# Batch inputs loaded in two transfers with a signal each, and the order of work laid out anew

**Trace summary.** One profiled execution on the slowest core, in us unless ns is written; L12 is line 12 of the kernel. 1 busy time (PEld: TensorE's weight loads), 2 busy tenths in 40 slices (PEclk: granted clock), 3 DMA queues, 4 the chain that ended last, 5 costly groups with the idle time before them and its releaser, 6 DMA issues.

```text
span 313.8 us, 6434 instructions
## 1 busy us (share of the span) xinstructions
PE 294.8 (94%) x2628; PEld 200.5 (64%) x2628; DVE 178.3 (57%) x328; ACT 122.7 (39%) x249; POOL 76.0 (24%) x104
## 2 busy tenths in 40 slices
PE   7799999999998999999999898999999999999993
PEld 3588844864776556565675464776566667876682
DVE  0569979779146777545857618843872136324431
ACT  2245251320553465175354574368127613122110
POOL 5002488301520533040010034040012111530013
PEclk9899999999999999999999999999999999999999
DMA  7999500100000000000000011012002201220001
GB/s 266 343 398 428 222 1 0 3 2 1 2 2 2 0 3 2 0 2 2 2 0 2 2 37 65 16 57 69 0 17 70 69 17 67 69 83 2 0 3 48
DMA packets 9707, 18.61 MB, mean 59 GB/s; under 512 B 2766, under 2 KB 6351, under 8 KB 9296
## 3 DMA queue, kind: packets, MB, share of 16 engines
q1 hardware_dynamic: 7088, 13.84, 11.6%
q0 software_dynamic: 1408, 3.15, 3.3%
q10 hardware_dynamic: 1184, 1.23, 1.3%
HBM read 15.33 MB, written 3.29 MB: 59 GB/s over the span
## 4 chain that ended last, share of the span: by engine, by line
PE 76%; DVE 8%; ACT 4%; issue 3%; DMA 3%; POOL 3%; SPq 1%; POOLq 0%; DVEq 0%
PE wide L1064 68%; PE wide L1100 3%; ACT probs L733 3%; DMA near<-in_near 3%; DVE mx L924 2%; PE wide L1268 2%; POOL token_at L603 2%; DVE mx L919 2%; PE wide L1395 2%; SPq L529 1%; DVE home L888 1%; PE wide L1219 1%; POOL rstd L595 1%; PE wide L1374 1%; ACT near L748 0%
## 5 line engine op out<-in xcount | busy, mean ns | idle before, releaser
L733 ACT ACTIVATE probs<-wide 128x1024 f32<-128x1024 f32 x56 | 54.6, 1024 | 26.6 <-PE wide L1064 26.6
L924 DVE TENSOR_REDUCE mx<-wide 128x4 f32<-128x1024 f32 x32 | 37.7, 1218 | 12.3 <-PE wide L1064 12.1
L1064 PE MATMUL wide<-qkv,TVL 128*128 128x512 f32 (+1 forms) x128 | 43.4, 488 | 0.4 <-DVE mx L919 0.3
L1064 PE MATMUL wide<-w_up,home 128*128 x128 | 40.2, 456 | 0.9 <-issue 0.7
L1064 PE MATMUL wide<-home,near 32*128 32x256 f32 (+2 forms) x528 | 39.6, 372 | 1.5 <-ACT home L767 0.8
L919 DVE TENSOR_REDUCE mx<-wide 128x4 f32<-128x1024 f32 (+1 forms) x24 | 28.2, 1218 | 18.2 <-PE wide L1064 18.2
L1064 PEld LDWEIGHTS wide<-qkv,TVL 128*128 128x128 f32 x128 | 23.5, 190 | 14.6 <-issue 13.0
L1064 PE MATMUL wide<-near,home 32*128 32x512 f32 (+1 forms) x256 | 31.0, 569 | 0.5 <-ACT near L710 0.4
L1064 PEld LDWEIGHTS wide<-home,near 32*128 32x128 f32 (+1 forms) x528 | 23.4, 185 | 12.6 <-issue 4.5
L1064 PEld LDWEIGHTS wide<-w_up,home 128*128 128x128 f32 x128 | 23.1, 190 | 11.8 <-issue 2.1
L629 POOL TENSOR_SCALAR_AFFINE_SELECT probs<-probs 128x512 f32<-128x512 f32 (+1 forms) x24 | 19.3, 814 | 46.5 <-ACT probs L733 46.5
(11 more groups left out here) (154 smaller groups left out, 417.6 us busy)
## 6 DMA issues: line engine op xcount, KB each, us to landing
w_up<-in_up SPq DMA_DIRECT2D x2, 1380.0 KB, 16.9
near<-in_near SPq DMA_DIRECT2D x4, 384.0 KB, 7.1
qkv<-in_qkv SPq DMA_DIRECT2D x2, 768.0 KB, 13.2
w_down<-in_down SPq DMA_DIRECT2D x1, 1536.0 KB, 22.2
X<-in_x SPq DMA_DIRECT2D x4, 256.0 KB, 11.8
x_rows<-X SPq DMA_DIRECT2D x4, 256.0 KB, 2.4
x_rows<-home SPq DMA_DIRECT2D x4, 256.0 KB, 2.1
norm_w<-in_norm_w SPq DMA_DIRECT2D x1, 512.0 KB, 9.5
```

The costliest lines, as they stand in the source:

```text
L733: act.activation(probs[slot][:], wide[place[scores, b, u // 2][u % 2 * 2] // 2][:], ACT.Exp).then_inc(done[name].sem, 1)
L924: dve.tensor_reduce(mx[:, b, n, 2 * hf:2 * hf + 2, 2 * ip:2 * ip + 2], wide[place["p1c", b, u // 2][u % 2 * 2] // 2][:].rearrange("p (j h ...
L1064: return nc.tensor.matmul(out, lhsT, rhs, start=start, stop=stop, skip_group_check=True, **kw)
```

**Starting point.**

| | before |
|---|---|
| median of 3 executions | 316.2 us (315.53 to 316.65) |
| the profiled execution, its own time | 315.53 us |
| its span in the trace | 313.8 us |
| PE (TensorE matmul) busy | 294.8 us, 94% |
| DVE (VectorE) busy | 178.3 us, 57% |
| ACT (ScalarE) busy | 122.7 us, 39% |
| POOL (GpSimd) busy | 76.0 us, 24% |
| PE's share of the chain that ended last | 76% |

**Task.**

```python
# layer 0: gated memory (memory: 256 rows of width 128 per batch)
memory_proj = memory @ W_mem.T
attn = softmax(x @ memory_proj.T / sqrt(256))
context = attn @ memory_proj
gate = sigmoid(concat(x, context) @ W_gate.T + b_gate)
x = rms_norm(x + gate * context, norm_w)
# layer 1: vm picks expert "v" or "l" of each token
q, k, v = split(where(vm, n(x) @ v_qkv, n(x) @ l_qkv)); q, k = rotary(q, k)
c = causal_attention(q, k, v)
x = x + where(vm, c @ v_dense, c @ l_dense)
x = x + cross_attention(n(x) @ cq_w, memory @ ckv_w) @ cdense_w
x = x + where(vm, mlp_v(n(x)), mlp_l(n(x)))
```

**Modification.** Each batch's `near` transfer is split in two: x transposed (256 KB) with the signal `in_loaded`, and the memory rows (128 KB) with a new signal `mem_loaded`, for which `am` now waits. On SyncE's queue, x transposed and `memT` of batches 1 to 3 move ahead; x of batch 0 and the memory rows of batches 1 to 3 follow; the norm weights, mask and positions come behind these. Bytes and arithmetic stay. Ranks and assumed landing times are changed, so the order of pieces on every engine is made anew.

```diff
-START = {"first": (-35.8, 12.7, 0.4, -48.6), "qkv": (-24.0, ...), "self": (-90.2, ...), "cross": (-22.6, ...), "mlp": (51.5, 70.9, 23.1, -65.9)}
-WANTED = {..., "ones": 84.7, ..., "trig": 165.1, ..., "turns": 72.2, ...}
+START = {"first": (-34.5, 13.4, -0.3, -50.2), "qkv": (-13.6, ...), "self": (-88.9, ...), "cross": (-22.0, ...), "mlp": (53.5, 70.9, 23.1, -76.3)}
+WANTED = {..., "ones": 76.7, ..., "trig": 188.6, ..., "turns": 73.1, ...}
-SOONER = {..., "hT.out0": 9.0, "cctxT": 24.0, "hT": 25.0, "pT": 69.0, "splitc": 74.0, "qT": -82.0, "turn": 292.0}
+SOONER = {..., "hT.out0": 19.0, "cctxT": 4.0, "hT": 8.0, "pT": 100.0, "splitc": 102.0, "qT": -104.0, "turn": 282.0, "cctx.out": -8.0, "s0.norm": 17.0}
-LOADED = {"in": (5.0, 8.0, 11.0, 15.0), "x": (10.0, 17.0, 21.0, 22.0), ...}
+LOADED = {"in": (4.6, 6.0, 8.0, 11.0), "x": (13.0, 18.0, 21.0, 22.0), ...}
...
-            load(near[0][:, 0:3 * S], t["near"][0], in_loaded[0])
+            load(near[0][:, 0:2 * S], t["near"][0, :, 0:2 * S], in_loaded[0])
+            load(near[1][:, 0:2 * S], t["near"][1, :, 0:2 * S], in_loaded[1])
             load(w_gate_mem, t["w_gate"][:, DC:2 * DC], gate_loaded)
-            load(near[1][:, 0:3 * S], t["near"][1], in_loaded[1])
+            load(memT[:, 1], t["memT"][1], memT_loaded[1])
+            load(near[2][:, 0:2 * S], t["near"][2, :, 0:2 * S], in_loaded[2])
+            load(near[0][:, 2 * S:3 * S], t["near"][0, :, 2 * S:3 * S], mem_loaded[0])
+            load(memT[:, 2], t["memT"][2], memT_loaded[2])
             load(w_gateT[:], t["w_gate"][:, 0:DC], gate_loaded)
             load(w_memT[:], t["w_memT"], gate_loaded)
-            load(memT[:, 1], t["memT"][1], memT_loaded[1])
+            load(near[3][:, 0:2 * S], t["near"][3, :, 0:2 * S], in_loaded[3])
+            load(memT[:, 3], t["memT"][3], memT_loaded[3])
             load(X[:, 0], t["x"][0], x_loaded[0])
-            load(near[2][:, 0:3 * S], t["near"][2], in_loaded[2])
-            load(memT[:, 2], t["memT"][2], memT_loaded[2])
+            for b in range(1, BATCH):
+                load(near[b][:, 2 * S:3 * S], t["near"][b, :, 2 * S:3 * S], mem_loaded[b])
             load(norm_w[:], t["norm_w"].partition_broadcast(P), norm_loaded)
             load(maski, t["mask"].partition_broadcast(P), mask_loaded)
             load(posi, t["pos"].partition_broadcast(P), pos_loaded)
-            load(near[3][:, 0:3 * S], t["near"][3], in_loaded[3])
-            load(memT[:, 3], t["memT"][3], memT_loaded[3])
             load(X[:, 1], t["x"][1], x_loaded[1])
...
             def am(b, _):
+                wait(mem_loaded[b], 0, 16)
                 wait(done["pT.out"], b)
```

More of the change, by code:

```diff
@@ L98 @@
 LANDS = {"gather": 2.8, "ids": 8.0, "rows": 4.0, "store.norm": 3.1}
-START = {"first": (-35.8, 12.7, 0.4, -48.6), "qkv": (-24.0, -40.8, 90.2, 271.0), "self": (-90.2, -6.3, 28.9, 12.5), "cross": (-22.6, -33.7, 16.5, 28.1), "mlp": (51.5, 70.9, 23.1, -65.9)}
-WANTED = {"product": 144.2, "bias": 63.1, "ones": 84.7, "masks": 212.9, "positions": 99.0, "trig": 165.1, "parts": 308.2, "experts": 0, "rank": 153.2, "turns": 72.2, "ids": 33.2, "rows": 161.1}
-SOONER = {"p2s": 6.0, "p1c": 6.0, "hT.out0": 9.0, "unheadc": -13.0, "cctxT.out": -15.0, "nmc": 16.0, "k.out": -17.0, "p1s": -22.0, "cctxT": 24.0, "hT": 25.0, "qk": -35.0, "v.out": -35.0, "nT.out": -38.0, "silu": 39.0, "nT": -44.0, "gate.add": 45.0, "pvs": 46.0, "am": -47.0, "cdense": 49.0, "tanh": -65.0, "sels": 67.0, "pT": 69.0, "ckv": 70.0, "splitc": 74.0, "miT": 75.0, "cdense.out": 76.0, "nms.out": 80.0, "qT": -82.0, "up": 89.0, "unheads": 92.0, "down": 95.0, "norm1": 110.0, "dense": -121.0, "cv.out": -155.0, "turn": 292.0}
+START = {"first": (-34.5, 13.4, -0.3, -50.2), "qkv": (-13.6, -40.8, 90.2, 271.0), "self": (-88.9, -6.3, 28.9, 12.5), "cross": (-22.0, -33.7, 16.5, 28.1), "mlp": (53.5, 70.9, 23.1, -76.3)}
+WANTED = {"product": 144.2, "bias": 63.1, "ones": 76.7, "masks": 212.9, "positions": 99.0, "trig": 188.6, "parts": 308.2, "experts": 0, "rank": 153.2, "turns": 73.1, "ids": 33.2, "rows": 161.1}
+SOONER = {"p2s": 6.0, "p1c": 6.0, "hT.out0": 19.0, "unheadc": -13.0, "cctxT.out": -15.0, "nmc": 16.0, "k.out": -17.0, "p1s": -22.0, "cctxT": 4.0, "hT": 8.0, "qk": -35.0, "v.out": -35.0, "nT.out": -38.0, "silu": 39.0, "nT": -44.0, "gate.add": 45.0, "pvs": 46.0, "am": -47.0, "cdense": 49.0, "tanh": -65.0, "sels": 67.0, "pT": 100.0, "ckv": 70.0, "splitc": 102.0, "miT": 75.0, "cdense.out": 76.0, "nms.out": 80.0, "qT": -104.0, "up": 89.0, "unheads": 92.0, "down": 95.0, "norm1": 110.0, "dense": -121.0, "cv.out": -155.0, "turn": 282.0, "cctx.out": -8.0, "s0.norm": 17.0}
 PULL = 0.005
@@ L108 @@
 CHANGE = 0.2
-LOADED = {"in": (5.0, 8.0, 11.0, 15.0), "x": (10.0, 17.0, 21.0, 22.0), "bias": 8.5, "sorting": 8.5, "mask": 14.0, "gate": 9.0, "qkv": 20.0, "late": 25.0, "mlp": 36.0}
+LOADED = {"in": (4.6, 6.0, 8.0, 11.0), "x": (13.0, 18.0, 21.0, 22.0), "bias": 8.5, "sorting": 8.5, "mask": 14.0, "gate": 9.0, "qkv": 20.0, "late": 25.0, "mlp": 36.0}
 def plan():
@@ L480, in build @@
         dense_loaded, up_loaded, down_loaded = Signal("dense_loaded"), Signal("up_loaded"), Signal("down_loaded")
-        in_loaded, memT_loaded, x_loaded = ([Signal(f"{n}_loaded{b}") for b in range(BATCH)] for n in ("in", "memT", "x"))
+        in_loaded, mem_loaded, memT_loaded, x_loaded = ([Signal(f"{n}_loaded{b}") for b in range(BATCH)] for n in ("in", "mem", "memT", "x"))
         mask_rows_loaded, sorting_loaded, ids_loaded = Signal("mask_rows_loaded"), Signal("sorting_loaded"), Signal("ids_loaded")
```

**Outcome.** The kernel now needs 1.0% more time.

| | before | after |
|---|---|---|
| median of 9 executions each | 316.25 us (315.53 to 317.06) | 319.87 us (318.10 to 323.87) |
| median of the executions that the ratio uses | 316.25 us | 319.72 us |
| ratio after / before, 95% interval | | 1.010 (1.0084 to 1.0117) |
| the profiled execution, its own time | 315.53 us | 320.17 us |
| its span in the trace | 313.8 us | 318.4 us |

What follows compares the result with a forecast made beforehand. TensorE was taken to bound the kernel, busy 294.8 of 313.8 us. Waits and slow matmuls summed to 3.5 us, less about 1 us leaves 2.6, so 313.6 us was predicted, range 311.5 to 316.1.

Steps and rivals of the forecast that it cites:

- it has slack until the gate at 19 us: Early TensorE work: the product of gate weights comes later, behind more bytes, but was claimed to have slack; no loss priced.
- that y and scores of batches 1 and 2 would simply fill the gaps: TensorE's first 15 us: it should find y and s0 of batches 1 and 2 in two gaps, 0.58 and 1.33 us.
- the place of the gain: TensorE's first 15 us: waits for landings go and the clock does not fall, 3.5 us in all.
- where it would be given back: From 40 to 60 us VectorE is busy, so TensorE arriving earlier may wait there; about 1 us taken off.
- the prediction's sum: First 15 us of TensorE: 0.58 + 1.33 of waits and 0.92 + 0.43 + 0.26 of slow matmuls, 3.5 us.
- The term that was too large: TensorE's early waits for memT of batch 1 and inputs of batch 2 would go, 0.58 + 1.33 us.
- the other term of the sum: After the batch 2 gap, y, transposes and next scores would no longer run slow: 0.92 + 0.43 + 0.26 us.
- The named danger: Between 30 and 60 us the new order makes TensorE wait for VectorE's norms; kernel ends near 317.5 us.
- that rival: Norm waits between 30 and 60 us and worse later stages, near 317.5 us; slower by over 0.3% given 0.10.

**Why the prediction was wrong.**

The prediction was 313.6 us, 2.6 us faster; the kernel became about 3.5 us slower, 319.72 against 316.25 us (ratio 1.010).

**The main cause.** The change put x and memory of the batches ahead of the gate weights on the queue, so the last gate transfer landed at about 13.3 us instead of 8.95. It stood ninth instead of fifth: it was issued at 4.70 us instead of 2.65, and then took 8.55 us instead of 6.3. The small product of gate weights still stood ahead of the scores of batch 1 in TensorE's list, and it waited for all three gate transfers: 3.03 us of idle TensorE, and slow matmuls behind it. The second part is the new order. It put batch 3 into the front, ahead of the first gate, and left TensorE waiting 2.0 us inside the front and 2.2 us for VectorE just ahead of the first qkv matmul: 1.26 us for the norms of batch 0, and 0.95 us that ends with VectorE's masked copy of their transposes. Let the product wait only for the weights that it reads, and the changed kernel takes 317.54 us; put back the old order alone, and it takes 318.50; do both, and it takes 314.67 us. So with the loads of the change, the wait costs 2.2 us in the new order and 3.8 in the old one. The order costs 1.2 us beside the wait and 2.9 once the wait is gone. Either way the wait is the larger part.

**The step that failed: "it has slack until the gate at 19 us".** The prediction saw that the gate weights come later and looked at who needs the product's result. That is not where the product waits. TensorE runs its list in order: while the product waited until 13.38 us, the scores of batch 1 stood behind it and ran at 15.22 us, although with the product freed those scores ran at 10.88 us without a wait. The slack of a result is no slack for the instruction that makes it. The Trainium skill, page "TensorE: Matmul & The Clock Gate", section "Step-by-step: what each phase is for", says that matmuls stay in program order and that only weight loads are pulled ahead. The trace agrees, by the 10.88 us with the product freed against 15.22 us.

**The second failed step: that y and scores of batches 1 and 2 would simply fill the gaps.** The prediction did not ask what the new order puts ahead of ready work. It put y of batch 3, which lands at about 13.3 us, there, and all gates behind all four attention fronts. With the product freed, this order still waited 1.41 us for that landing. One number decides about half of the order's cost: with the assumed landing of x of batch 3 put back from 11.0 to 15.0 us and the product freed, the kernel took 315.27 us (0.9978 of before, interval 0.9943 to 1.0013) instead of 317.54 (1.0025, interval 1.0003 to 1.0047).

**What was right: the place of the gain, and where it would be given back.** Old order and free product together, with the loads of the change, are 1.9 us faster than the kernel before (ratio 0.9936), where the prediction's sum was 3.5 us less 1 us. There y of batch 2 moved from 13.24 to 11.88 us, and its matmuls took 1.03 us instead of 2.05. The term that was too large is the wait. The 1.91 us of waits for landings went, but TensorE waited for VectorE and ScalarE instead (1.25 us at the first transposes alone): up to the first qkv matmul its waits add up to 3.34 us, against 2.90 before. So the gain that was measured is the other term of the sum, the 1.6 us of slow matmuls. The named danger, TensorE waiting for VectorE's norms between 30 and 60 us, came in the changed kernel: 1.26 and 0.95 us, against 0.53 us before. It was priced at 317.5 us and given one chance in ten, without the wait for the gate weights in it; that the kernel ended on this side is no merit of that rival.

**The earlier x transposed of batch 0 brought nothing.** The first scores ran at 7.34 us before and 7.52 after: they wait for ScalarE, whose table load takes 1.28 us from 5.52 us on (5.70 after), right behind the last transfer that ScalarE issues (until 5.49 us, 5.67 after). TensorE only waited longer for it, 1.18 us instead of 0.75.

**The later stages lost nothing.** From the first qkv matmul to the end of the span it is 273.1 us before (313.8 - 40.73) and 272.2 after (318.4 - 46.17). The many changed ranks hardly show behind that matmul. What stays open is the rest of the order's cost, between 315.27 and 314.67 us (0.42 points of the ratio). The trace shows a 1.76 us wait behind the late mask, and the first qkv matmul 1.8 us later; but the wait wasn't isolated, and the two times come from different chips.

**What to carry to other kernels.**

When a transfer moves back on a queue, look for every instruction that waits on its signal and ask what stands behind that instruction in its engine's list, not when its result is needed; and give a small early piece a signal of its own, for the bytes that it reads alone. Where an order is laid out from assumed landing times, measure every landing that moved: here three of them were off (gate weights 9.0 against about 13.3 us, x of batch 3 11.0 against about 13.3, mask 14.0 against 17.9; the mask's was off before the change too, at 16.3). An order that looks tuned for earlier landings can put the latest transfer in front of work that was ready.

**What the runs showed of the hardware.**

The fall of TensorE's clock after a wait is not the same in each execution. In the changed kernel the qkv group behind waits of 1.26 and 0.95 us took 3.67 us in the execution shown; in another execution of the same kernel, behind waits of 1.28 and 0.95 us, it took 6.61 us (timeline of PE of that one):

```profile
47.21 6.61 PE L1067 MATMUL wide<-qkv,TVL 128*128 128x512 f32 x8 [0.95 <-issue]
```

With the product freed, behind waits of 1.27 and 0.96 us, it took 5.20 us. The windows of that kernel show the lower level in this stretch, and the full one around its earlier waits of 1.41 and 0.77 us:

```profile
8.00:14.00 6.00, 4.59 (x22) 3.76 (x21) 4.19 (x13) 1.57 (x6) 0.00 (x0) 1.00 1.01 330
14.00:18.00 4.00, 3.23 (x17) 2.64 (x17) 2.48 (x8) 2.68 (x10) 0.00 (x0) 1.00 1.05 390
42.00:46.00 4.00, 3.13 (x4) 1.50 (x5) 3.69 (x8) 2.25 (x12) 3.44 (x5) 0.57 0.01 0
```

With the product freed and batch 3 assumed later, three waits of 1.09, 0.77 and 1.76 us came within 7 us and the granted clock stayed at 1.00. Nor does the length of a wait settle it: y of batch 3 took 1.10 us behind a wait of 1.94 us (product freed and the gate of batch 0 earlier) and 2.05 us behind one of 1.61 us (model told of the gate landing). The Trainium skill, page "TensorE: Matmul & The Clock Gate", section "HAM oscillation — how this bites in real kernels", tells of waits for transfers that throw the array back to half rate, so that the next matmuls run slow. The traces agree behind the 3.03 us wait (granted clock 0.50), and they show it too where the wait was for VectorE. So a single trace can't say what such a gap costs: the same order gave 316.76 and 321.25 us in two executions of the kernel whose model was told of the gate landing, with mean granted clocks of 0.999 and 0.980.
